# Attention and mixture-of-experts in one kernel: an order of its own for the second iteration, and down weights loaded ahead of the scatter's wait

## The chip, the cores and the metric

One core of a Trainium2 chip runs the whole kernel. The metric is the device time in microseconds (us) of one execution; lower is better. The time before is 697.52 us, the median of three runs (696.82 to 697.78).

## The reference

The input x is (2, 1024, 128) float32. It is normalised over the last axis (xn), put through a 16-head attention with heads of 64 and, beside it, through a mixture of 64 experts of which each token uses 3; the two results are multiplied and added to x.

```python
xn = _layernorm(x, axis=-1)
# attention
scores = jnp.einsum('bach,baCh->bacC', k, q)
attn = softmax(where(causal, scores, -MASK_VAL) / sqrt(64))
z = jnp.einsum('bacC,baCh->bach', attn, v)
s = jnp.einsum('aeh,bach->bce', W_O, z)
# experts: the top 3 of 64, at most 64 tokens each
top_l, top_i = jax.lax.top_k(xf @ gate_w + gate_b, K)
buf = zeros((E, C, D)).at[fe, pos].set(xf[tok], mode='drop')
h = gelu(einsum('ecd,edh->ech', buf, w1) + b1)
y = einsum('ech,ehd->ecd', h, w2) + b2
rows = y[fe, minimum(pos, C - 1)] * (fg * valid)
out = x + s * silu(sum of the rows of each token)
```

## The kernel before

**Attention.** The program is an outer loop over 8 pairs of heads (`iterations`: `body(0, "first")`, `body(1, "second")`, a hardware loop over 2 to 6 with `"mid"`, `body(7, "last")`, and a short `"end"`). An iteration has 32 steps (`ITEMS`), one for each of 2 batches, 8 row tiles of 128 and 2 heads. In step s PE computes the scores of item s (L597 to L600) into one of two banks `ps_s`, VectorE takes the row minimum (L1026), ScalarE the exponential (L766), and PE transposes the probabilities of item s - 2 (L612). Row tile i has i + 1 blocks of 128 columns, so steps 0 and 16 are short and steps 15 and 31 long.

**The misc banks.** Everything else of PE goes through two banks `ps_m`, used in strict turn. A table says after which step each use comes: `q`, `k`, `v` are projections (L554, L558) for this iteration's batch 1 or the next one's batch 0, `rsum` and `pv` and `out` finish the attention of half a batch (L640, L661, L669). Four uses belong to the experts, which are done in pairs, five pairs an iteration: `tok` transposes the 128 gathered rows of a pair (L676), `up` multiplies them by w1 (L680), `hidT` transposes the result of the gelu (L686) and `down` multiplies it by w2 (L693). The ups of one iteration have their hidT and down in the next. The tables are `FIRST`, `MIDDLE` and `FINAL`; `misc_plan` picks one, and the second iteration uses `MIDDLE` without its hidT and down. Every engine walks the same table, so each waits in the table's order.

**The scatter.** The first iteration also routes the tokens. POOL then scatters their rows to `slots` in DRAM with 48 indirect DMAs (L521); each adds 16 to `scattered`.

**SP's queue.** SP issues all other DMAs in one program order, each wait holding back all that stands behind it. `stack(b)` is 12 DMAs (L359) that lay out q and k of a batch for its scores, and needs the batch's k. `load_up(pair, e)` (L362) is four: the tokens' rows from `slots`, w1, and b1 in two halves; tok waits for all four. `load_down` (L370) is four: w2 and b2 of each expert of the pair. `load_wo` brings the output weights, `load_heads` those of q, k and v for the next pair. In the second iteration before the change SP does: `load_heads(2)`; wait for `scattered`; `load_up` 0, 1 and 2; `load_wo`; `stack(1)` once k of batch 1 is done (step 11); `load_up` 3 and 4, each after an up; five `load_down`; `stack(0)` after step 26; `load_up` of the next iteration's 0 and 1.

Of the kernel before, what the change touches and what calls it, by code (L numbers as in the profile page):

```python
# [53 lines left out]
TILES = B * S // P  # L54
ROWS = S // P
E, CAP, HID, K = 64, 64, 512, 3
# [8 lines left out]
MID_FFN, LAST_FFN = 5, 2  # L65
# [13 lines left out]
def chunk_plan():  # L79
# [22 lines left out]
FIRST = {  # L102
# [4 lines left out]
    29: [("out", 1, 0), ("out", 0, 1)], 31: [("v", 0, 1)],  # L107
}

FINAL = {  # L110
    1: [("tok", 5), ("q", 1, 0), ("rsum", 1, 1)], 3: [("tok", 6), ("pv", 1, 1), ("hidT", 0)], 4: [("up", 5)],
    5: [("hidT", 1)], 6: [("down", 0), ("q", 1, 1), ("k", 1, 0)], 7: [("down", 1), ("hidT", 2), ("hidT", 3)],
# [7 lines left out]
def misc_plan(kind):  # L120

    def has(use):
        left = use[0] in ("rsum", "pv", "out") and use[1:] == (1, 1)
        return {"second": use[0] not in ("hidT", "down"), "end": left}.get(kind, True)

    table = {"first": FIRST, "last": FINAL}.get(kind, MIDDLE)
    steps = {s: [use for use in uses if has(use)] for s, uses in table.items()}
    number = {use: n for n, use in enumerate(use for s in sorted(steps) for use in steps[s])}
    return steps, number
# [30 lines left out]
def build(nc, x, wq, wk, wv, wo, gate_w, gate_b, w1, b1, w2, b2, out):  # L160
# [6 lines left out]
    with ExitStack() as ctx:  # L167
        def sb(name, shape, dt=F32):
            return ctx.enter_context(nc.sbuf_tensor(name, shape, dt))
# [4 lines left out]
        def sem(name):  # L174
            return ctx.enter_context(nc.semaphore(name))
# [37 lines left out]
        tok = sb("tok", [P, 3, D])  # L213
# [6 lines left out]
        hidT = sb("hidT", [P, 2, HB, P])  # L220
# [56 lines left out]
        scattered = sem("scattered")  # L277
# [29 lines left out]
        def misc(p, kind, use):  # L307

            n = BEFORE[kind] + PLAN[kind][1][use]
            if kind != "mid":  # L310
                return n % 2, n // 2, n
            return n % 2, n // 2 + (p - FIRST_MID) * (USES["mid"] // 2), n + (p - FIRST_MID) * USES["mid"]
# [28 lines left out]
        def _(sp):  # L341
# [4 lines left out]
            def load_heads(pair):  # L346
                for i, w in enumerate((wq, wk, wv)):
                    sp.dma_start(w_qkv[:, i, :], w[pair, :, :]).then_inc(w_in, 16)

            def load_wo(pair):  # L350
                sp.dma_start(w_o[:, :], wo[pair, :, :]).then_inc(wo_in, 16)

            def stack(b, what="qk"):

                moves = {"q": ((q_hl, 0, 0), (q_hl, 1, 1)),
                         "k": ((k_hh, 0, 2), (k_hh, 1, 2), (k_ll, 0, 3), (k_ll, 1, 3))}
                for dst, half, i in (move for one in what for move in moves[one]):
                    for h in range(2):
                        sp.dma_start(dst[b][DH * half:DH * half + DH, h, :],  # L359
                                     parts[DH * h:DH * h + DH, i, :]).then_inc(stacked[b], 16)  # L360

            def load_up(pair, e):  # L362

                sp.dma_start(tok[:, e % 3, :], slots[bass.ds(pair * P, P), :]).then_inc(ffn_in[e], 16)
                sp.dma_start(w1_sb[:, e % 3, :, :],
                             w1[bass.ds(pair * 2, 2), :, :].rearrange("e d h -> d e h")).then_inc(ffn_in[e], 16)
                for i in range(2):
                    sp.dma_start(b1_sb[64 * i:64 * i + 64, e % 3, :],
                                 b1[bass.ds(pair * 2 + i, 1), :].to_broadcast([64, HID])).then_inc(ffn_in[e], 16)

            def load_down(pair, e):
                for i in range(2):
                    sp.dma_start(w2_sb[:, e, i, :, :].rearrange("p a b -> p (a b)"),
                                 w2[bass.ds(pair * 2 + i, 1), :, :].rearrange("e (p t) d -> (e p) (t d)", t=HB)
                                 ).then_inc(down_in[e], 16)
                    sp.dma_start(b2_sb[64 * i:64 * i + 64, e, :],
                                 b2[bass.ds(pair * 2 + i, 1), :].to_broadcast([64, D])).then_inc(down_in[e], 16)
# [17 lines left out]
            def body(p, kind):  # L395
                first_pair = (p - 1) * MID_FFN


                def number(value):
                    return value if isinstance(value, int) else sp.snap(sp.to_reg(value))  # L400

                def done(use):
                    return misc_done[misc(p, kind, use)[0]], number(misc(p, kind, use)[1] + 1)

                if kind == "end":
                    return
                scored_before = number(p * ITEMS)
                scored_half = number(p * ITEMS + ITEMS // 2)
                k_done = {(b, i): done(("k", b, i)) for b in ((0, 1) if kind != "last" else (1,)) for i in range(2)}
                own = kind in ("second", "mid")  # L410
                left = kind in ("mid", "last")
                up_done = [done(("up", e)) for e in range(MID_FFN)] if own else []
                down_done = [done(("down", e)) for e in range(MID_FFN)] if left else []
                if kind != "first":
                    out_made = number(misc(p, kind, ("out", 1, 1))[2] + 1)
                split = number(p + 1)
                stores = number(16 * (p - 1))

                if kind != "last":
                    sp.wait_ge(w_split, split)  # L420
                    load_heads(p + 1)
                if kind == "second":

                    sp.wait_ge(scattered, 16 * TILES * K)
                    load_up(0, 0)
                    load_up(1, 1)
                if own:
                    load_up(first_pair + 2, 2)

                def results_out(e):  # L430

                    if left:
                        sp.wait_ge(*down_done[e])
                        store_y(first_pair - MID_FFN + e, e)
                    if own or left and e < LAST_FFN:
                        load_down(first_pair + e, e)

                if kind == "last":
                    for e in range(LAST_FFN):
                        results_out(e)  # L440
                if kind != "first":
                    sp.wait_ge(misc_ready, out_made)
                    load_wo(p)
                if kind == "last":
                    for e in range(LAST_FFN, MID_FFN):
                        results_out(e)
                    for e in range(LAST_FFN):
                        sp.wait_ge(*done(("down", MID_FFN + e)))
                        store_y(first_pair + e, e)

                for i in range(2):
                    sp.wait_ge(*k_done[1, i])
                if kind != "first":
                    sp.wait_ge(scores_ready, scored_before)
                stack(1)
                if kind == "last":

                    sp.wait_ge(stacked[1], 192 * (p + 1))
                    sp.dma_start(x_late, x_v).then_inc(x_again, 16)
                    return  # L460
                if own:
                    for e in (3, 4):
                        sp.wait_ge(*up_done[e - 3])
                        load_up(first_pair + e, e)
                for e in range(MID_FFN):
                    results_out(e)

                for i in range(2):
                    sp.wait_ge(*k_done[0, i])
                sp.wait_ge(scores_ready, scored_half)  # L470
                if kind == "mid":

                    for e in range(MID_FFN):
                        sp.wait_ge(y_stored[e], stores)
                stack(0)
                if own:
                    for e in (0, 1):
                        sp.wait_ge(*up_done[3 + e])
                        load_up(first_pair + MID_FFN + e, e)

            def store_y(pair, e):
                sp.dma_start(results[bass.ds(pair * P, P), :], y_sb[:, e, :]).then_inc(y_stored[e], 16)
# [661 lines left out]
```

## Time and profile before

| | us |
|---|---|
| median of three runs | 697.52 |
| lowest, highest | 696.82, 697.78 |
| span of the profiled execution | 696.7 |
| PE busy | 630.2 (90%) |
| DVE busy | 443.5 (64%) |
| ACT busy | 435.8 (63%) |
| POOL busy | 100.1 (14%) |

The profiled execution is one more run of the same program; its own time is known as its span, from the first to the last instruction, and the runs' times hold in addition the little that lies around that. Busy shares are means over the whole span, so what a change in one place is worth is read from that place. In a profile's rows L12 is line 12 of the kernel before, as printed above. PE is TensorE's matmuls, DVE VectorE, ACT ScalarE, POOL GpSimd, SPq the queue of SyncE; PEclk is the clock that was granted to TensorE as a share of the full 2.4 GHz.

### The profile page before, as it was taken

To read this page: it belongs to the slowest core of one execution; us is meant where nothing else is said; L and a number is where in the kernel's file an instruction comes from. 1 tells how busy PE (TensorE), PEld (TensorE's weight loads), DVE (VectorE), ACT (ScalarE), POOL (GpSimd) and SP (SyncE) were. 2 spreads that over 40 slices of the span, in tenths; PEclk is the share of its full clock that TensorE was granted. 3 is DMA by queue.
4 is the path that set the end of the run, shared out by engine and by line. 5 is a ranking of instruction groups with operands and counts; after the bars stand their busy time and mean duration, and the time that the engine had idled before them with its cause. 6 is when DMAs were issued, how large, how long until landed. Compare 5 with 4: busy or idle time off the path is not lost.

```text
span 696.7 us, 15188 instructions
## 1 busy us (share of the span) xinstructions
PE 630.2 (90%) x4888; PEld 407.9 (59%) x4888; DVE 443.5 (64%) x834; ACT 435.8 (63%) x1032; POOL 100.1 (14%) x113
## 2 busy tenths in 40 slices
PE   3688998299999999999999999999999999998980
PEld 1555565155667756666667756666667756575540
DVE  7589574165756758475756758475756758466783
ACT  3365664256587656866587656866587756877540
POOL 2001777200000000000000000000000000017773
PEclk9699999589999999999999999999999999999995
DMA  3604140545650577145750477145750477126223
GB/s 98 205 1 99 38 119 16 149 102 172 169 177 18 129 217 212 60 115 149 191 174 18 125 231 197 57 121 145 191 172 21 124 230 189 45 82 180 52 54 83
DMA packets 66068, 85.82 MB, mean 123 GB/s; under 512 B 10280, under 2 KB 31164, under 8 KB 66032
## 3 DMA queue, kind: packets, MB, share of 16 engines
q1 hardware_dynamic: 62960, 80.84, 42.3%
q0 software_dynamic: 3072, 4.52, 2.6%
q8 instruction: 20, 0.33, 0.2%
q14 instruction: 16, 0.13, 0.1%
HBM read 53.54 MB, written 8.39 MB: 89 GB/s over the span
## 4 chain that ended last, share of the span: by engine, by line
PE 69%; POOL 12%; DVE 8%; issue 6%; DMA 2%; ACT 2%; POOLq 1%; SPq 0%; DVEq 0%; ACTq 0%
PE ps_t L612 14%; PE ps_m L661 14%; PE ps_s L597 8%; PE ps_s L598 7%; POOL slots_dram L521 6%; PE ps_m L680 5%; PE ps_m L693 5%; PE ps_m L554 4%; POOL w_sb L530 4%; PE ps_m L669 3%; PE ps_m L686 3%; PE ps_m L558 2%; POOL b_sb L530 2%; DVE row_min L1026 2%; PE ps_s L600 2%
## 5 line engine op out<-in xcount | busy, mean ns | idle before, releaser
L766 ACT ACTIVATE probs<-ps_s,row_min 128x128 f32<-128x128 f32 (+7 forms) x256 | 190.0, 742 | 221.0 <-DVE row_min L1026 218.7
L1026 DVE TENSOR_REDUCE row_min<-ps_s 128x1 f32<-128x128 f32 (+7 forms) x256 | 190.9, 754 | 58.8 <-PE ps_s L600 55.4
L612 PE MATMUL ps_t<-ident,probs 128*128 128x128 f32 x1152 | 177.9, 279 | 8.6 <-DVE probsT L1041 5.7
L612 PEld LDWEIGHTS ps_t<-ident,probs 128*128 128x128 f32 x1152 | 124.5, 142 | 32.0 <-issue 8.8
L597 PE MATMUL ps_s<-q_hl,k_hh 128*128 128x512 f16 (+3 forms) x384 | 127.7, 333 | 13.0 <-ACT probs L766 8.7
L661 PE MATMUL ps_m<-probsT,v_sb 128*64 128x512 f32 (+3 forms) x768 | 130.9, 490 | 0.3 <-ACT probsT L785 0.3
L598 PE MATMUL ps_s<-q_hl,k_ll 128*128 128x512 f16 (+3 forms) x384 | 121.8, 330 | 0.0
L785 ACT ACTIVATE probsT<-ps_t 128x128 f32<-128x128 f32 (+3 forms) x256 | 110.8, 433 | 2.6 <-PE ps_t L612 1.8
L530 POOL DMA_INDIRECT w_sb<-results_dram,from_slot x36 | 36.2, 1004 | 507.6 <-DMA results_dram<-y_sb 496.9
L661 PEld LDWEIGHTS ps_m<-probsT,v_sb 128*64 128x64 f32 x768 | 52.8, 137 | 77.6 <-issue 68.1
L1041 DVE COPY probsT<-ps_t 128x512 f32<-128x512 f32 x128 | 87.4, 683 | 6.2 <-PE ps_t L612 6.0
L901 DVE SCALAR_TENSOR_TENSOR parts<-ps_m,parts 128x512 f16<-128x512 f32 x64 | 42.1, 687 | 58.1 <-ACT parts L733 58.1
L597 PEld LDWEIGHTS ps_s<-q_hl,k_hh 128*128 128x128 f16 x384 | 38.3, 100 | 64.0 <-issue 24.0
L1070 DVE TENSOR_TENSOR z_sb<-ps_m,rec_rows 128x512 f32<-128x512 f32 x32 | 22.0, 689 | 64.4 <-PE ps_m L661 64.3
L600 PE MATMUL ps_s<-mask,ident_b 128*128 128x128 bf16 x256 | 56.8, 222 | 0.0
L521 POOL DMA_INDIRECT slots_dram<-xn,to_slot x48 | 46.8, 976 | 62.0 <-issue 62.0
L554 PE MATMUL ps_m<-xT_hl,w_hl 128*128 128x512 f16 x192 | 50.9, 395 | 2.1 <-DVE parts L901 1.3
L766 ACT ACTIVATION_READ_ACCUMULATOR probs<-ps_s,row_min 128x1 f32 x256 | 50.8, 198 | 0.0
L598 PEld LDWEIGHTS ps_s<-q_hl,k_ll 128*128 128x128 f16 x384 | 38.1, 99 | 20.8 <-issue 1.1
L733 ACT ACTIVATE parts<-ps_m 128x512 f16<-128x512 f32 x64 | 36.2, 604 | 4.8 <-PE ps_m L554 4.6
L669 PE MATMUL ps_m<-w_o,z_sb 128*128 128x128 f32 x256 | 34.4, 279 | 2.3 <-issue 2.3
L669 PEld LDWEIGHTS ps_m<-w_o,z_sb 128*128 128x128 f32 x256 | 30.9, 192 | 7.4 <-DVE tokT L1083 4.9
(94 smaller groups left out, 585.2 us busy)
## 6 DMA issues: line engine op xcount, KB each, us to landing
w_sb<-w_in SPq DMA_DIRECT2D x32, 512.0 KB, 3.7
w_sb<-w_in SPq DMA_DIRECT2D x64, 256.0 KB, 2.9
q_hl<-parts SPq DMA_DIRECT2D x64, 128.0 KB
k_hh<-parts SPq DMA_DIRECT2D x64, 128.0 KB
k_ll<-parts SPq DMA_DIRECT2D x64, 128.0 KB
b_sb<-b_in SPq DMA_DIRECT2D x64, 128.0 KB, 3.7
slots_dram<-w_sb SPq DMA_DIRECT2D x4, 512.0 KB, 4.1
tok<-slots_dram SPq DMA_DIRECT2D x32, 64.0 KB, 2.0
```

The source lines that it names most:

```text
L521: pool.indirect_dma_start(slots, bass.IndirectOffsetOnAxis(ap=to_slot[:, n:n + 1], axis=0), xn[:, t, :], None, bounds_check=E * CAP - 1, o ...
L530: pool.indirect_dma_start(gathered[t // GRP][:, t % GRP, k, :], None, results, bass.IndirectOffsetOnAxis(ap=from_slot[:, n:n + 1], axis=0) ...
L554: last = pe.matmul(ps_m[bank][:, :], w, x[:, at:at + W4], start=(m == 0), stop=(m == 2))
L597: pe.matmul(o, k_hh[b][:, h, rows], q_hl[b][:, h, cols], start=True, stop=False)
L598: last = pe.matmul(o, k_ll[b][:, h, rows], q_hl[b][:, h, cols], start=False, stop=not has_diagonal)
L612: last = pe.transpose(ps_t[n % 2][:, P * (j % GRP):P * (j % GRP) + P], probs[:, t % SLOTS, P * j:P * j + P], ident[:, :])
L661: last = pe.matmul(o[DH * h:DH * h + DH, off:W4], v_sb[b][:, j, DH * h:DH * h + DH], probsT[g][:, h, j, off:W4], start=(j == 0), stop=(j = ...
L669: last = pe.matmul(o[:, P * i:P * i + P], z_sb[:, g, P * i:P * i + P], w_o[:, :], start=True, stop=True)
L766: act.activation(probs[:, t % SLOTS, 0:n], ps_s[t % 2][:, 0:n], ACT.Exp, bias=row_min[:, t % 4:t % 4 + 1], scale=-1.0, accum_out=row_sum[: ...
L785: act.activation(probsT[g][:, h, GRP * g:i + 1, P * (i % GRP):P * (i % GRP) + P], ps_t[n % 2][:, 0:P * m].rearrange("p (a b) -> p a b", b= ...
L1026: dve.tensor_reduce(row_min[:, t % 4:t % 4 + 1], ps_s[t % 2][:, 0:P * (i + 1)], AX_X, ALU.min).then_inc(min_ready, 1)
L1041: dve.tensor_copy(probsT[1][:, h, 0:GRP, P * (i % GRP):P * (i % GRP) + P], ps_t[n % 2][:, :].rearrange("p (a b) -> p a b", b=P)).then_inc( ...
```

## The change

Three things. The second iteration gets a table of its own, `SECOND`, in which tok, up and nothing else of the experts stands, all of it from step 18 on. In SP's program the wait for the scatter goes from before `load_up` 0 to behind `stack(1)`, with `load_up` 0 to 2 behind it. And the five `load_down` of the second iteration, so far behind `load_up` 4, go ahead of that wait, directly behind `stack(1)`.

```diff
+SECOND = {
+    1: [("rsum", 1, 1)], 2: [("pv", 1, 1)], 4: [("out", 1, 1)], 5: [("q", 1, 0), ("q", 1, 1)],
...
+    16: [("out", 0, 0), ("v", 1, 1)], 17: [("rsum", 0, 1)], 18: [("tok", 0)], 19: [("tok", 1), ("up", 0)],
...
 def misc_plan(kind):
 
     def has(use):
         left = use[0] in ("rsum", "pv", "out") and use[1:] == (1, 1)
-        return {"second": use[0] not in ("hidT", "down"), "end": left}.get(kind, True)
-
-    table = {"first": FIRST, "last": FINAL}.get(kind, MIDDLE)
+        return left if kind == "end" else True
+
+    table = {"first": FIRST, "second": SECOND, "last": FINAL}.get(kind, MIDDLE)
...
                 if kind != "last":
                     sp.wait_ge(w_split, split)
                     load_heads(p + 1)
-                if kind == "second":
-
-                    sp.wait_ge(scattered, 16 * TILES * K)
-                    load_up(0, 0)
-                    load_up(1, 1)
-                if own:
+                if kind == "mid":
                     load_up(first_pair + 2, 2)
 
                 def results_out(e):
 
-                    if left:
-                        sp.wait_ge(*down_done[e])
-                        store_y(first_pair - MID_FFN + e, e)
-                    if own or left and e < LAST_FFN:
+                    sp.wait_ge(*down_done[e])
+                    store_y(first_pair - MID_FFN + e, e)
+                    if kind == "mid" or e < LAST_FFN:
                         load_down(first_pair + e, e)
...
                 stack(1)
+                if kind == "second":
+                    for e in range(MID_FFN):
+                        load_down(first_pair + e, e)
+                    sp.wait_ge(scattered, 16 * TILES * K)
+                    for e in range(3):
+                        load_up(e, e)
...
-                for e in range(MID_FFN):
-                    results_out(e)
+                if kind == "mid":
+                    for e in range(MID_FFN):
+                        results_out(e)
```

On SP's queue in the second iteration, before (`tok<-slots_dram`, `w_sb<-w_in 128x2x512` and `b_sb<-b_in 64x512` are a `load_up`; `w_sb<-w_in 128x512` and `b_sb<-b_in 64x128` half a `load_down`):

```order
L348 DMA w_qkv<-wv_in 128x128
L364 DMA tok<-slots_dram 128x128 [waits scattered]
L365 DMA w_sb<-w_in 128x2x512
L368 DMA b_sb<-b_in 64x512 x2
...
L351 DMA w_o<-wo_in 128x128 [waits misc_ready]
L359 DMA q_hl<-parts 64x1024 [waits scores_ready,misc_done1,misc_done0]
L359 DMA q_hl<-parts 64x1024 x3
L359 DMA k_hh<-parts 64x1024 x4
L359 DMA k_ll<-parts 64x1024 x4
L364 DMA tok<-slots_dram 128x128 [waits misc_done0]
```

And in the changed kernel, whose line numbers are 9 higher there:

```order
L357 DMA w_qkv<-wv_in 128x128
L360 DMA w_o<-wo_in 128x128 [waits misc_ready]
L368 DMA q_hl<-parts 64x1024 [waits scores_ready,misc_done1,misc_done0]
L368 DMA q_hl<-parts 64x1024 x3
L368 DMA k_hh<-parts 64x1024 x4
L368 DMA k_ll<-parts 64x1024 x4
L382 DMA w_sb<-w_in 128x512
L385 DMA b_sb<-b_in 64x128
...
L373 DMA tok<-slots_dram 128x128 [waits scattered]
L374 DMA w_sb<-w_in 128x2x512
L377 DMA b_sb<-b_in 64x512 x2
```

The scatter's wait with the first three `load_up` has gone from the head of the iteration's queue to behind the stack and 20 transfers of `load_down`, of which one w_sb and b_sb pair of ten is shown.

On PE, at steps 8 to 9 of the second iteration before:

```order
L612 MATMUL ps_t<-ident,probs 128x128 x4
L676 MATMUL ps_m<-ident,tok 128x128
L597 MATMUL ps_s<-q_hl,k_hh 128x512
L598 MATMUL ps_s<-q_hl,k_ll 128x512
L597 MATMUL ps_s<-q_hl,k_hh 128x128
L598 MATMUL ps_s<-q_hl,k_ll 128x128
L600 MATMUL ps_s<-mask,ident_b 128x128
L612 MATMUL ps_t<-ident,probs 128x128 x4
L676 MATMUL ps_m<-ident,tok 128x128
```

And in the changed kernel at steps 18 to 20, where the toks now stand (line numbers 10 higher):

```order
L622 MATMUL ps_t<-ident,probs 128x128
L686 MATMUL ps_m<-ident,tok 128x128
L607 MATMUL ps_s<-q_hl,k_hh 128x256
L608 MATMUL ps_s<-q_hl,k_ll 128x256
L610 MATMUL ps_s<-mask,ident_b 128x128
L622 MATMUL ps_t<-ident,probs 128x128
L686 MATMUL ps_m<-ident,tok 128x128
L690 MATMUL ps_m<-w_sb,tokT 64x512 x2
L607 MATMUL ps_s<-q_hl,k_hh 128x384
L608 MATMUL ps_s<-q_hl,k_ll 128x384
L610 MATMUL ps_s<-mask,ident_b 128x128
L622 MATMUL ps_t<-ident,probs 128x128 x2
```

The first two toks are gone from behind the transposes of steps 8 and 9 and stand behind those of steps 18 and 19, the first up with them.

## Rows read from the trace of the kernel before

**Rows 1.** Page, part 2: 40 slices of 17.4 us; busy and clock in tenths.

```profile
PE   3688998299999999999999999999999999998980
...
PEclk9699999589999999999999999999999999999995
```

**Rows 2.** Windows: second iteration, then a middle one: PE, PEld, DVE, ACT, POOL, PEclk, DMA.

```profile
104.80:194.00 89.20, 72.11 (x488) 43.93 (x489) 46.48 (x77) 44.83 (x113) 17.49 (x18) 0.89 0.46 123
194.00:272.00 78.00, 78.00 (x612) 50.53 (x611) 50.20 (x84) 53.93 (x130) 0.00 (x0) 1.00 0.51 141
```

**Rows 3.** Waits of PE from 100 to 200: total us, times, longest.

```profile
PE ps_m L676 <- DMA b_sb<-b_in: 13.2, 2, 12.0
PE ps_s L597 <- ACT probs L766: 1.9, 1, 1.9
...
PE ps_s L597 <- DMA k_ll<-parts: 1.1, 1, 1.1
```

**Rows 4.** The scatter's line: duration ns, first and last start.

```profile
L521 POOL DMA_INDIRECT slots_dram<-xn,to_slot x48: 971/971/1164, 66.4 to 126.6; - x48
```

**Rows 5.** Timeline, SP: start us, us, queue, line, transfer.

```profile
103.10 0.44 SPq L348 DMA_DIRECT2D w_qkv<-wv_in  x1
128.78 0.33 SPq L364 DMA_DIRECT2D tok<-slots_dram  x1
...
134.19 1.12 SPq L368 DMA_DIRECT2D b_sb<-b_in  x2
...
146.83 2.42 SPq L359 DMA_DIRECT2D q_hl<-parts  x4
...
151.87 3.04 SPq L359 DMA_DIRECT2D k_ll<-parts  x4
...
166.42 0.58 SPq L373 DMA_DIRECT2D w_sb<-w_in  x1
...
178.15 0.47 SPq L376 DMA_DIRECT2D b_sb<-b_in  x1
...
223.96 2.42 SPq L359 DMA_DIRECT2D q_hl<-parts  x4
```

**Rows 6.** Timeline, PE, second iteration: start us, us, line, count, idle before.

```profile
122.22 0.61 PE L612 MATMUL ps_t<-ident,probs 128*128 128x128 f32 x4
134.81 0.45 PE L676 MATMUL ps_m<-ident,tok 128*128 128x128 f32 x1 [11.98 <-DMA b_sb<-b_in]
...
138.46 0.45 PE L676 MATMUL ps_m<-ident,tok 128*128 128x128 f32 x1 [1.17 <-DMA b_sb<-b_in]
...
144.76 0.38 PE L597 MATMUL ps_s<-q_hl,k_hh 128*128 128x512 f16 x1
...
152.36 1.08 PE L680 MATMUL ps_m<-w_sb,tokT 128*64 128x512 f32 x4
...
162.36 0.27 PE L676 MATMUL ps_m<-ident,tok 128*128 128x128 f32 x1
...
163.96 0.39 PE L612 MATMUL ps_t<-ident,probs 128*128 128x128 f32 x2
...
169.17 5.81 PE L661 MATMUL ps_m<-probsT,v_sb 128*64 128x512 f32 x32
```

**Rows 7.** Timeline, PE, a middle iteration, steps 9 to 11.

```profile
214.43 0.38 PE L597 MATMUL ps_s<-q_hl,k_hh 128*128 128x512 f16 x1
...
215.48 0.27 PE L676 MATMUL ps_m<-ident,tok 128*128 128x128 f32 x1
...
217.29 0.38 PE L597 MATMUL ps_s<-q_hl,k_hh 128*128 128x512 f16 x1
...
218.54 0.65 PE L686 MATMUL ps_m<-ident,hid 128*128 128x128 f32 x4
219.03 0.38 PE L597 MATMUL ps_s<-q_hl,k_hh 128*128 128x512 f16 x1
```

**Rows 8.** Windows at the end of the down loads: as rows 2.

```profile
180.00:182.00 2.00, 2.00 (x17) 1.40 (x16) 1.66 (x3) 0.89 (x2) 0.00 (x0) 1.00 0.26 94
```

More of the change, by code:

```diff
@@ L108 @@
 }
+SECOND = {
+    1: [("rsum", 1, 1)], 2: [("pv", 1, 1)], 4: [("out", 1, 1)], 5: [("q", 1, 0), ("q", 1, 1)],
+    11: [("k", 1, 0), ("k", 1, 1)], 13: [("v", 1, 0)], 14: [("rsum", 0, 0)], 15: [("pv", 0, 0)],
+    16: [("out", 0, 0), ("v", 1, 1)], 17: [("rsum", 0, 1)], 18: [("tok", 0)], 19: [("tok", 1), ("up", 0)],
[3 rows of a table added]
+}
 FINAL = {
```

3 rows, old and new, of the table SECOND are left out of this document.

## The prediction

> **What bounds the kernel now.** I read the page's slices first [rows 1]: PE is at 9 tenths almost everywhere, apart from the start, the end and the eighth slice (122 to 139 us), where it falls to 2 while its granted clock falls to 5 tenths. Then the stretches [rows 2]: the second iteration (104.8 to 194.0) takes 89.2 us with PE busy for 72.1 of them, a middle iteration takes 78.0 and is all PE. So the program is bound by PE, and the second iteration holds the one large hole. The waits of PE in it come next [rows 3]: 13.2 us in two waits on a DMA of L368, the last transfer of `load_up`, the longest 12.0; the others are 1.9 on an exponential and 1.1 on the stacked keys. POOL's 48 scatters explain the hole: the last starts at 126.6 [rows 4], SP starts the first `load_up` at 128.78 [rows 5], having issued nothing since 103.5, and tok 0, placed at step 8, is reached by PE at 122.83 (122.22 + 0.61) and starts at 134.81 [rows 6].
>
> Two intervals matter below. From SP's first issue of a `load_up` to the tok that needs it: 134.81 - 128.78 = 6.03 us. The second tok follows 3.65 later (138.46), though SP's issues are 2.2 apart (three `load_up` in 134.19 + 1.12 - 128.78 = 6.5 us [rows 5]): the transfers set that pace. PE's end of step 20, with tok 0 to 2 and up 0 and 1 done, is at 163.96 + 0.22 = about 164.2 [rows 6]. In the changed order the same work is done by the end of step 20 as well, so the change is worth the shift of that moment.
>
> **PE's part of the change.** Tok 0, tok 1 and up 0 leave steps 8, 9 and 14 and come at steps 18, 19 and 19; tok 2 and up 1 go from step 19 to 20, up 2 from 25 to 22. Nothing is added or dropped: five toks, five ups, before as after. Cost of the work itself 0; what counts is when tok 0 is reached and when its rows are there.
>
> **PE's arrival.** Steps 9 to 11 come straight after 122.83. A middle iteration takes from its step 9 (214.43) to SP's first stack DMA (223.96) 9.5 us, of which 2.3 are FFN work that the second iteration lacks (tok, down, two hidT; [rows 5, 7]): 7.2 us, so stack 1 would start at 130.0. In the second iteration before, the same steps ran at the low clock: 134.81 to 146.83 is 12.0, less a wait of 1.17 and two toks of 0.24 (from a tok to PE's next start at the low clock): 10.4, so 133.2. The truth lies between: without FFN work between them PE meets the exponentials (it waited 1.91 for one just ahead of step 8, and the clock in the record drops at 122.9, which it may do again). I take 131.5, the middle. From step 12 (144.76) to tok 2's place (162.36) before took 17.6 us, less up 0 (1.0) and step 19's scores and transpose (0.4): 16.2 to the end of step 18. From step 12 at about 129.6 PE reaches tok 0 at 146, or 147 with a short wait for stack 1 (1.1 in the one case [rows 3]).
>
> **SP's queue, where the change turns.** After it, SP loads w_o for the iteration without the scatter's wait: 0.6 us of issue, hidden, since SP has nothing to do then. Then come stack 1 and then all 20 transfers of `load_down`, and only behind them the scatter's wait and `load_up` 0 to 2. Scattered rows are no longer the issue (there by 128.8). SP's own issue is: stack 1 takes 151.87 + 3.04 - 146.83 = 8.1; the 20 down transfers 178.15 + 0.47 - 166.42 = 12.2 [rows 5]. So `load_up` 0 is first issued at 131.5 + 8.1 + 12.2 = 151.8, and tok 0 starts 6.03 later, at 157.8; the DMA engines still work off the down weights for some 2 us after SP's last issue of them (share 0.26 in 180 to 182 [rows 8]), for which I add 0.4: **158.2**. PE has been there since 146 or 147. The 12 us wait is not removed, it moves ten steps on, from the scatter to SP's queue. No down weight is needed before the third iteration, so their early place buys nothing.
>
> **The sum.** Tok 0 at 158.2; step 19 at the low clock 0.8; tok 1 not before 158.2 + 3.65 = 161.85 (a wait of 2.6 where it was 1.17, since step 19 is a short one); tok 1 0.24; up 0, 1.0 to its successor's start at full clock (row of 1.08 [rows 6]) and 2.0 at the low one; step 20, 0.62 at full, 1.25 at low; tok 2 0.24; up 1 1.8. End of step 20: 167.4, against 164.2. **+3.2 us.** After it the same work follows: `load_up` 3 and 4 are issued at about 165 and 168 and wanted at steps 25 and 29, 13 us and more later; stack 0 waits for step 26 as before. The clock comes back at about the same distance from the waking, so it is paid once in both. Against the profiled span this makes 696.7 + 3.2 = 699.9; the runs' median lies 0.8 above that span, so 700.7.
>
> The Trainium skill (DMA: Bandwidth & Descriptors, section Rules for kernel authors) says to issue a DMA early, compute meanwhile and wait on its semaphore late, as the fixed setup cost then overlaps. By that rule alone the down loads would be free, and the change a gain; what that would give is the first rival. The trace speaks for the queue instead: the 12.2 us are SP's own, one issue after another, and what stands behind them waits.
>
> **Bounds.** Start of stack 1: 130.0 to 133.2, worked out above, -1.5 and +1.7. The 20 down issues: at the shortest rows of single issues (0.44 and 0.47 [rows 5], gaps of 0.05) 10.1, so -2.1; an upper end of 13.5, as a single issue can take 0.8 more, +1.3. Landing: 6.0 to 7.5, -0.4 and +1.1. All low: 700.7 - 4.0 = 696.7; all high: 700.7 + 4.1 = 704.8. Within 0.2% (1.4 us) a measurement of this kernel can't tell it from no change; that is 696.1 to 698.9.
>
> **Rivals.**
> 1. *The wait really goes* (faster). If the down issues cost the queue little, or `load_up` 0 gets out otherwise, tok 0's rows are there at 131.5 + 8.1 + 6.0 = 145.6, just ahead of PE. Then 13.15 us of waits and 3.6 us of low clock (7.2 busy us at half speed after 134.81) are gone: 697.5 - 16.8 = 680.7. It decides from the point where `load_up` 0 is issued before 148.6, 3.2 ahead of my figure. For it: the hole before is real, and PE is otherwise full. Against it: SP's order, and even the shortest issues bring 131.5 + 8.1 + 10.1 = 149.7. Chance 0.11, taking in half-way cases between 681 and 696.
> 2. *A draw.* Stack 1 at 130.0 and the down issues in 11.5: tok 0 at 130.0 + 8.1 + 11.5 + 6.4 = 156.0, the end of step 20 9.2 later as in the sum, 165.2, so 698.5, within 0.2%. It needs both to be short. Chance 0.14.
> 3. *The low clock lasts longer.* Here the second wait (2.6 us) comes soon after the waking, and if the clock stays down until the prob-value product of step 23, the 5 us of full-clock work from 164.2 to 169.2 [rows 6] take 10: 705.7; if it lasts through that product (5.8 more) 711. The Trainium skill (TensorE: Matmul & The Clock Gate, section What's actually happening) says that activity releases the throttle and that idling is what puts it back; by it a broken start is slower to recover, and the sum would come to this rival's 705.7. Before, a wait of 1.17 us after the waking went with 8.4 us at the low level. Chance 0.12.
> 4. *My forecast*: the wait moves to tok 0 at step 18, 698.9 to 704.8. Chance 0.63.
>
> That the change doesn't do what it says: it does put down loads and w_o ahead of the wait, but the loads have no reader that was late.
>
> **Numbers.** Forecast 700.7. Slower by over 0.2%: 0.63 + 0.12 = 0.75; within: 0.14; faster: 0.11. The range takes in the forecast, nearly all of the draw and rival 3's nearer figure: 697.0 to 706.5, which leaves out rival 1, the far end of rival 3 and a little of the draw, less than 2 in 10.
>
> **What would show it.** In the trace of the changed kernel: no wait of PE at step 8 or 9; SP's stack 1 at 130 to 133; the down loads straight behind it, for about 12 us; the first tok's load at about 152; PE waiting 10 to 12 us at tok on a DMA of the b1 line, from about 147 to 158, then again 2 to 3 us; the low clock after it rather than at 134; middle iterations of 78.0 as before. Wrong if the wait at tok is under 8 us or absent, if SP's stack 1 starts outside 130 to 133.2, or if a middle iteration changes its length.

## The result: 0.7% slower, the wait moved and did not go

| | us |
|---|---|
| before, median of 4 runs | 697.42 (696.82 to 697.78) |
| changed, median of 4 runs | 702.80 (701.86 to 703.04) |
| ratio, 95% interval | 1.0070 (1.0056 to 1.0085) |
| span of the changed kernel's profiled execution, its own time | 700.1, 701.86 |

The change costs 5.4 us. The forecast was 700.7 with a range of 697.0 to 706.5. The page of the changed kernel, to be held against [rows 1]: the hole of the eighth slice is now in the ninth (4 tenths) and the tenth (7).

```profile
span 700.1 us, 15188 instructions
...
PE   4688998847999999999999999999999999998980
...
PEclk9989999987999999999999999999999999999996
```

SP's timeline (start us, us, queue, line, transfer; answers to [rows 5]):

```profile
116.08 0.33 SPq L360 DMA_DIRECT2D w_o<-wo_in  x1
131.47 2.39 SPq L368 DMA_DIRECT2D q_hl<-parts  x4
...
137.55 2.79 SPq L368 DMA_DIRECT2D k_ll<-parts  x4
140.40 0.58 SPq L382 DMA_DIRECT2D w_sb<-w_in  x1
...
151.41 0.48 SPq L385 DMA_DIRECT2D b_sb<-b_in  x1
151.93 0.58 SPq L373 DMA_DIRECT2D tok<-slots_dram  x1
```

Load_wo goes out at 116.08. Stack 1 starts at 131.47 and ends at 140.34, the 20 down transfers fill SP from 140.40 to 151.89 without a gap, and right behind them, at 151.93, comes the first token load. The scatter's wait holds nothing any more; SP itself is late. Between 116.4 and 131.47 SP issues nothing.

PE's timeline (start us, us, line, count, in brackets the idle time before it and what ended it; answers to [rows 6]):

```profile
122.11 0.61 PE L622 MATMUL ps_t<-ident,probs 128*128 128x128 f32 x4
122.55 0.39 PE L607 MATMUL ps_s<-q_hl,k_hh 128*128 128x512 f16 x1
...
133.15 1.15 PE L622 MATMUL ps_t<-ident,probs 128*128 128x128 f32 x6 [1.60 <-DVE probsT L1051]
...
158.88 0.45 PE L686 MATMUL ps_m<-ident,tok 128*128 128x128 f32 x1 [11.48 <-DMA b_sb<-b_in]
...
161.64 0.45 PE L686 MATMUL ps_m<-ident,tok 128*128 128x128 f32 x1 [1.57 <-DMA b_sb<-b_in]
162.01 1.98 PE L690 MATMUL ps_m<-w_sb,tokT 128*64 128x512 f32 x4
...
165.39 1.08 PE L690 MATMUL ps_m<-w_sb,tokT 128*64 128x512 f32 x4
166.40 0.34 PE L607 MATMUL ps_s<-q_hl,k_hh 128*128 128x384 f16 x1
...
169.92 1.08 PE L690 MATMUL ps_m<-w_sb,tokT 128*64 128x512 f32 x4 [0.62 <-DVE parts L911]
```

Step 9 follows step 8 without a wait (122.11, 122.55). PE does steps 9 to 18 and then waits 11.48 us at tok 0 and 1.57 at tok 1, where it was 11.98 and 1.17. Step 20 ends at 166.40, against 164.2.

```profile
PE ps_m L686 <- DMA b_sb<-b_in: 13.0, 2, 11.5
...
PE ps_t L622 <- DVE probsT L1051: 2.2, 3, 1.6
PE ps_t L622 <- ACT probsT L795: 1.7, 3, 0.9
...
PE ps_m L690 <- DVE parts L911: 0.6, 1, 0.6
```

The waits of PE (us in total, times, longest; [rows 3] before) say the same, 13.0 at the toks where it was 13.2, and something more: 1.7 on ScalarE's copies of the transposed probabilities have come up, and the wait of 0.3 on VectorE at step 23 (before, at 168.42) is now one of 0.6 at step 22, ahead of up 2. Without the experts' work between them, steps 9 to 17 run against the other engines: PE waits 0.34 and 0.94 us for ScalarE at step 10 and 1.60 for VectorE at step 13, where it was 1.27. The clock fell with the new wait and came back about 6 us after its end, where it took 8.4 before (windows of 4 us; PEclk is the third number from the end):

```profile
149.00:153.00 4.00, 0.00 (x0) 0.00 (x0) 0.00 (x0) 0.00 (x0) 0.00 (x0) 0.83 0.83 236
...
157.00:161.00 4.00, 1.19 (x5) 0.74 (x5) 0.72 (x2) 0.65 (x4) 0.00 (x0) 0.50 1.06 272
...
165.00:169.00 4.00, 4.00 (x23) 1.80 (x22) 2.02 (x5) 2.23 (x7) 0.00 (x0) 0.96 0.40 117
```

The changed kernel had a second, shorter spell at the low level in this execution, at about 134 to 138, right behind the wait of 1.60 us at step 13. A scores matmul of 512 columns, 0.39 us at 122.55, takes 0.63 in it:

```profile
135.00 0.63 PE L607 MATMUL ps_s<-q_hl,k_hh 128*128 128x512 f16 x1
```

It cost the time nothing here: whatever PE loses before tok 0, it waits less there.

**From the trace to the medians.** The shift is 2.2 us at the end of step 20 and 2.8 in the first middle iteration (stack 1 starts at 226.79, before at 223.96). The 0.6 between them are waits of the new order: 0.31 more on VectorE ahead of up 2 (0.62 for 0.31) and 0.46 on ScalarE at step 26 (183.12), of which closer spacing elsewhere gives some 0.2 back. At the start of the last output stores it is 2.75 (677.74, now 680.49), so no middle iteration changed. The last sum of gathered rows waits a little longer for its gather; 0.5 of that is one gather that took POOL 1.52 us (682.34), where none of the last ones took more than 1.13 before (VectorE, the row of before first, then the changed kernel's):

```profile
688.65 0.88 DVE L997 TENSOR_SCALAR xn<-w_sb,gate 128x128 f32<-128x128 f32 x4 [7.02 <-DMA w_sb<-results_dram,from_slot]
```
```profile
692.06 0.87 DVE L1007 TENSOR_SCALAR xn<-w_sb,gate 128x128 f32<-128x128 f32 x4 [7.71 <-DMA w_sb<-results_dram,from_slot]
```

That makes 3.4 us between the two spans. The remaining 2.0 is, but for rounding, the choice of the executions: in every later run a run's time is its span plus 1.7 to 1.9, so the profiled execution of before (696.7) took about 698.5, 1.0 above its median, and that of the changed kernel took 701.86, 0.9 below its own.

### The profile page after: what moved, and what is told of

Same layout as the page of the kernel before. It is cut to its first block, busy times and chain, and to the rows that moved or that the text cites. A ratio compares the mean times of both kernels' runs of the same rounds, so it can differ in the third digit from the quotient of the medians.

```text
span 700.1 us, 15188 instructions
## 1 busy us (share of the span) xinstructions
PE 634.0 (91%) x4888; PEld 409.3 (58%) x4888; DVE 443.5 (63%) x834; ACT 436.1 (62%) x1032; POOL 100.5 (14%) x113
## 4 chain that ended last, share of the span: by engine, by line
PE 70%; DVE 9%; POOL 6%; issue 5%; SPq 4%; ACT 3%; DMA 2%; POOLq 0%; DVEq 0%; ACTq 0%
PE ps_m L671 15%; PE ps_t L622 14%; PE ps_s L607 8%; PE ps_s L608 7%; PE ps_m L690 5%; PE ps_m L703 5%; PE ps_m L564 4%; POOL w_sb L540 4%; PE ps_m L679 3%; PE ps_m L696 3%; DVE row_min L1036 2%; SPq L368 2%; PE ps_m L568 2%; POOL b_sb L540 2%; PE ps_s L610 2%
## 5 line engine op out<-in xcount | busy, mean ns | idle before, releaser
L690 PE MATMUL ps_m<-w_sb,tokT 128*64 128x512 f32 x128 | 35.4, 632 | 0.6 <-DVE parts L911 0.6
```

Source lines behind the costliest of these rows:

```text
L690: last = pe.matmul(o[64 * i:64 * i + 64, :], tokT[:, e % 2, 64 * i:64 * i + 64], w1_sb[:, e % 3, i, :], start=True, stop=True)
```

## The experiments

All ran beside the kernel before on the same chip; ratios are to it. The kernel before had medians of 698.32 (first four), 697.57 (next four) and 698.45 (last two), its single runs lying between 695.75 and 700.16.

| kernel | median us | ratio, 95% interval |
|---|---|---|
| e1_down_last | 689.57 | 0.9879 (0.9856 to 0.9902) |
| e2_down_idle | 688.21 | 0.9862 (0.9842 to 0.9881) |
| e3_down_two | 694.93 | 0.9958 (0.9944 to 0.9973) |
| e4_table_only | 693.03 | 0.9929 (0.9911 to 0.9947) |
| e7_changed_again | 701.92 | 1.0067 (1.0043 to 1.0090) |
| e5_w1_early | 686.06 | 0.9837 (0.9812 to 0.9861) |
| e6_toks_13 | 688.59 | 0.9869 (0.9845 to 0.9892) |
| e8_filler | 703.79 | 1.0084 (1.0058 to 1.0110) |
| e9_filler_twice | 702.87 | 1.0069 (1.0054 to 1.0084) |
| e10_old_table | 694.04 | 0.9940 (0.9926 to 0.9954) |

My theory: the down loads in SP's queue hold up the token loads. The rivals: the new table itself costs, or the traffic does, or the low clock does.

### e1_down_last: the down loads behind load_up 4 again

```diff
                 stack(1)
                 if kind == "second":
-                    for e in range(MID_FFN):
-                        load_down(first_pair + e, e)
                     sp.wait_ge(scattered, 16 * TILES * K)
...
+                if kind == "second":
+                    for e in range(0, MID_FFN):
+                        load_down(first_pair + e, e)
                 if kind == "mid":
```

> The changed kernel with one part undone: the five load_down stand behind load_up 4 again, so that behind stack 1 come the scatter's wait and load_up 0 to 2. Queue theory (the down issues of 11.5 us stand in front of the token loads): load_up 0 is issued at about 140.4 instead of 151.9, tok 0 starts at about 147 without a long wait, tok 1 waits 2 to 3 us as its transfer follows 3.65 us later, the clock stays up, and the time is about 687 (684 to 690). Rival (the table is what costs: experts' work bunched in the later half holds up PE, VectorE or the clock): little is won back, 699 or more, and the wait at tok 0 stays.

689.57, 13 us under the changed kernel and 8.7 under the one before. SP's first token load and PE's toks:

```profile
139.98 0.58 SPq L373 DMA_DIRECT2D tok<-slots_dram  x1
```
```profile
146.85 0.27 PE L687 MATMUL ps_m<-ident,tok 128*128 128x128 f32 x1
...
149.50 0.30 PE L687 MATMUL ps_m<-ident,tok 128*128 128x128 f32 x1 [2.00 <-DMA b_sb<-b_in]
```

Load_up 0 goes out 12 us earlier, tok 0 starts at 146.85 with no wait before it, as PE reaches it, and the toks behind wait 2.0 and 0.69. One part undone takes the loss back and turns it into a gain: the early down loads are the cause. It is 2.6 above the 687 expected, inside the range of 684 to 690.

### e3_down_two: two of the five ahead, three behind

```diff
                 if kind == "second":
-                    for e in range(MID_FFN):
+                    for e in range(2):
                         load_down(first_pair + e, e)
...
+                if kind == "second":
+                    for e in range(2, MID_FFN):
+                        load_down(first_pair + e, e)
```

> The changed kernel with two of the five load_down ahead of the scatter's wait and three behind load_up 4. Queue theory: 3 x 2.3 = 6.9 us less ahead of load_up 0, issued at 145.0, tok 0 at 152.0, PE waits 4.5 to 5 us; the time is 7 us less than the changed kernel's, 696, and up to 2 less again if the clock falls for a shorter time. Rival (any early down load costs, or none does): near 703 or near 687.

```profile
144.72 0.58 SPq L373 DMA_DIRECT2D tok<-slots_dram  x1
```
```profile
150.39 0.30 PE L689 MATMUL ps_m<-ident,tok 128*128 128x128 f32 x1 [3.58 <-DMA b_sb<-b_in]
...
153.19 0.45 PE L689 MATMUL ps_m<-ident,tok 128*128 128x128 f32 x1 [2.11 <-DMA b_sb<-b_in]
```

The time follows the dose. With none, two and five `load_down` ahead, load_up 0 goes out at 139.98, 144.72 and 151.93, and the medians are 689.57, 694.93 and 702.80: 5.4 us for the first 4.7 of delay and 7.9 for the next 7.2. Tok 0 came earlier than expected (150.39, not 152.0), as the first load landed 5.7 us after its issue.

### e2_down_idle: the down loads still earlier, where SP was idle

```diff
                     sp.wait_ge(misc_ready, out_made)
                     load_wo(p)
+                if kind == "second":
+                    for e in range(MID_FFN):
+                        load_down(first_pair + e, e)
...
                 if kind == "second":
-                    for e in range(MID_FFN):
-                        load_down(first_pair + e, e)
                     sp.wait_ge(scattered, 16 * TILES * K)
```

> The changed kernel with the five load_down moved further ahead, behind load_wo, where SP had nothing to issue from 116.4 to 131.5. Queue theory: they take 116.4 to about 128, stack 1 starts at 131.5 as before, load_up 0 at 140.4, and the time is that of the kernel with the down loads last, about 687. Rival (the traffic of the down weights costs, wherever it stands ahead of the token loads): the scatter or the token loads are late, the time nearer to 700.

```profile
116.18 0.44 SPq L382 DMA_DIRECT2D w_sb<-w_in  x1
...
131.20 2.42 SPq L368 DMA_DIRECT2D q_hl<-parts  x4
...
140.14 0.58 SPq L373 DMA_DIRECT2D tok<-slots_dram  x1
```

688.21. The same 20 transfers ahead of the same wait, only ahead of stack 1 too: they take 116.18 to 127.64, stack 1 starts at 131.20 as before, and load_up 0 at 140.14. The bytes are the same as in the changed kernel, so moving them does not cost some 14 us between the two; the place in the queue decides. What the traffic adds where it runs right ahead of the token loads is small: from load_up 0's issue to tok 0 the changed kernel takes 6.95 us (151.93 to 158.88), the kernel before 6.03 and e3 5.67. It stands beside e1 within their ranges.

### e4_table_only: the new table, SP's order of before

```diff
                     load_heads(p + 1)
+                if kind == "second":
+                    sp.wait_ge(scattered, 16 * TILES * K)
+                    for e in range(3):
+                        load_up(e, e)
```

(with the down loads behind load_up 4, as in e1)

> The table SECOND alone: SP's order is the one of the kernel before, with the scatter's wait and load_up 0 to 2 ahead of load_wo and stack 1, and load_down behind load_up 4. Queue theory: the wait for the scatter now holds stack 1: it is issued at about 136 to 144, PE waits some 4 us for the stacked keys at step 16, none at the toks; about 688 (685 to 691). Rival (the table costs): 697 or more.

```profile
148.03 0.29 PE L608 MATMUL ps_s<-q_hl,k_hh 128*128 128x128 f16 x1 [7.58 <-DMA k_ll<-parts]
...
154.43 0.27 PE L687 MATMUL ps_m<-ident,tok 128*128 128x128 f32 x1
```

693.03, 5.3 under the kernel before, so the table does not cost by itself. But 5 us over what I expected: the wait at step 16 is 7.58 us, not 4, as stack 1, issued at 136.22 to 144.57 behind three load_up, landed at about 148, and PE had reached step 16 at 140.4, earlier than I had reckoned. The clock fell too (0.53 in 145 to 149, windows of 4 us).

### e10_old_table: SP's order of e5 with the old table

```diff
-    table = {"first": FIRST, "second": SECOND, "last": FINAL}.get(kind, MIDDLE)
+    table = {"first": FIRST, "second": OLD_SECOND, "last": FINAL}.get(kind, MIDDLE)
```

(`OLD_SECOND` is `MIDDLE` without hidT and down; the rest is e5_w1_early, below)

> SP's order of e5_w1_early (w1, b1 and the down weights ahead, only the token loads behind the scatter) with the table of the kernel before, tok 0 at step 8. If both parts are needed: PE still waits at step 8 for the scatter, from 122.5 until the token rows land at about 131, 8 to 8.5 us instead of 12, tok 1 no longer waits, the clock falls; 697.6 - 4 - 1.2 = 692.4, some 6 us over e5_w1_early. Rival (SP's order alone gives all): 686 to 688. Rival (the table alone matters): 697.

```profile
133.25 0.45 PE L699 MATMUL ps_m<-ident,tok 128*128 128x128 f32 x1 [10.62 <-DMA tok<-slots_dram]
```
```profile
131.38 1.29 SPq L375 DMA_DIRECT2D tok<-slots_dram  x3
```
```profile
127.45 0.97 POOL L544 DMA_INDIRECT slots_dram<-xn,to_slot  x1 [0.30 <-issue]
```

694.04: each half alone wins 4 to 5 us (e10, e4), both together 11.5 (e5). The wait at step 8 is 10.62 us, more than the 8 to 8.5 expected, since SP could issue the token loads only 3.9 us after the start of the last scatter. Before, it was 2.2 (126.6 to 128.78 [rows 4, 5]).

### e5_w1_early: only the token rows behind the scatter

```diff
                     load_heads(p + 1)
+                if kind == "second":
+                    sp.wait_ge(routed, 1)
+                    for e in range(3):
+                        load_w1(e, e)
...
                     load_wo(p)
                 if kind == "second":
                     for e in range(MID_FFN):
                         load_down(first_pair + e, e)
+                    sp.wait_ge(scattered, 16 * TILES * K)
+                    for e in range(3):
+                        load_tok(e, e)
```

(on e2; `load_up` is cut into `load_tok`, its first DMA, and `load_w1`, the other three; nothing stands behind stack 1 any more)

> On the kernel with the down loads at SP's idle place: w1 and b1 of the first three pairs are loaded at the head of the second iteration, behind a wait for the routing, and only the three token loads wait for the scatter, now ahead of stack 1. Queue theory: nothing of SP's queue is late any more; the waits of 2.1 us at tok 1 and 2 go, the time is 2 us less than with e2_down_idle, about 686. Rival (traffic of 2.5 MB of w1 and b1 beside the scatter slows the scatter or the stack): no gain, or a wait at step 16.

```profile
130.46 1.29 SPq L373 DMA_DIRECT2D tok<-slots_dram  x3
131.86 2.41 SPq L368 DMA_DIRECT2D q_hl<-parts  x4
```
```profile
132.76 1.16 PE L633 MATMUL ps_t<-ident,probs 128*128 128x128 f32 x6 [1.60 <-DVE probsT L1062]
...
147.05 0.27 PE L697 MATMUL ps_m<-ident,tok 128*128 128x128 f32 x1
...
147.91 1.08 PE L701 MATMUL ps_m<-w_sb,tokT 128*64 128x512 f32 x4
```

686.06, the fastest kernel of the study, 16 us under the changed one. No tok waits any more. The token loads go out at 130.46, 4.2 us after the last scatter's start (126.25), where the kernel before took 2.2, so the scatter lands some 2 us later with the down weights moving beside it; stack 1 starts 0.4 to 0.7 later and PE waits 0.15 us for it at step 16. What is left are mainly waits on the other engines: 1.60 on VectorE at 132.76, 0.94 on ScalarE at step 10 and 0.62 on VectorE ahead of up 2.

### e6_toks_13: toks 0 and 1 and up 0 back into steps 13 and 14

```diff
-    13: [("v", 1, 0)], 14: [("rsum", 0, 0)], 15: [("pv", 0, 0)],
+    13: [("v", 1, 0), ("tok", 0)], 14: [("rsum", 0, 0), ("tok", 1), ("up", 0)], 15: [("pv", 0, 0)],
```

> As e5_w1_early, with tok 0 at step 13 and tok 1 and up 0 at step 14, where PE waits for VectorE and ScalarE (about 2 us in steps 12 to 15 of e2_down_idle). If work of the experts fills such waits: 0.5 to 1.5 us less than e5_w1_early, about 685. Rival: those waits end by VectorE's own work, to which the copies of tok and the addition of up 0 add 1.3 us, so no gain or 0.5 us more.

```profile
132.04 1.15 PE L633 MATMUL ps_t<-ident,probs 128*128 128x128 f32 x6 [1.60 <-DVE probsT L1062]
...
138.32 1.73 PE L701 MATMUL ps_m<-w_sb,tokT 128*64 128x512 f32 x4 [2.10 <-ACT rec_rows L842]
```

688.59, 2.5 over e5: neither gain nor the 0.5 of the rival. The wait of 1.60 on VectorE at step 13 stays, and up 0 adds one of 2.10 on ScalarE's rec_rows: behind rsum and tok 1 in the turn of the two misc banks it needs rsum's bank back. The clock fell behind it too (0.70 in 137 to 141). Filling holes with moved work made a new one.

### e7_changed_again: the size of the loss

> The changed kernel itself once more, beside the kernel before, for the size of the loss: the traces put it at 2.8 us up to the last iteration, the medians at 5.4, with runs of the kernel before spread over 2.3 us. Queue theory: 2.5 to 4.5 us slower. Rival (something beside the second iteration costs as well): 5 us or more, and a difference at another place in the trace.

701.92 against 697.57, 4.4 us by the medians, and 1.0067 agrees with 1.0070. The output stores start at 680.12, 2.4 after those of before, and the span is 699.6. So the place is the second iteration, and the size is 4 to 5 us by the medians and 2.4 to 3.4 by the traces. I had put "5 or more" as the mark of a second cause; there is none in the trace. One thing differs although it is the same program. The wait of 1.60 us at step 13 is there again, but this time the clock stayed at full level behind it, where it fell before:

```profile
133.00:137.00 4.00, 3.76 (x35) 3.06 (x36) 2.67 (x4) 2.68 (x7) 0.00 (x0) 1.00 0.89 204
```

PE reached step 15 1.65 us sooner (136.94, in the first profile 138.59), then waited 1.30 us for stack 1 at step 16, and came to tok 0 at 147.64 against 147.40.

### e8_filler and e9_filler_twice: the price of the low clock

```diff
                     if what == "tok":
+                        if kind == "second" and own == 0:
+                            for _ in range(50):
+                                pe.matmul(o[:, :], xT_hl[:, 0, 0:P], xT_hl[:, 0, 0:W4], start=True, stop=True)
                         pe.wait_ge(ffn_in[e], 64 * p)
```

(e9: `own < 2`, with 50 ahead of tok 0 and 11 ahead of tok 1)

> The changed kernel with 50 more matmuls of 512 columns ahead of tok 0's wait, whose results are overwritten; by a scores matmul's spacing of 0.216 us they take 10.8 us and fit into the wait of 11.5. They only keep PE at work. If the low clock after the wait costs what its rows say (step 18 to 20 in 7.5 us, with 1.6 of wait, against about 3.6 at full clock), tok 0 starts at 158.9 as before, the clock is 1.0 from there, and the time is 1.5 to 2.5 us less than the changed kernel's. Rival (the clock plays no part, or the matmuls come too late for tok 0): the same time or more.

```profile
158.59 0.33 PE L689 MATMUL ps_m<-ident,tok 128*128 128x128 f32 x1 [1.98 <-DMA b_sb<-b_in]
...
162.12 0.45 PE L689 MATMUL ps_m<-ident,tok 128*128 128x128 f32 x1 [2.81 <-DMA b_sb<-b_in]
162.50 1.98 PE L693 MATMUL ps_m<-w_sb,tokT 128*64 128x512 f32 x4
```

With 50 matmuls the clock is full when tok 0 starts (1.00 in 157 to 161), but tok 1 waits 2.81 us and up 0 runs at the low clock again (1.98). 703.79, no gain (e7, the changed kernel beside it, had 701.92): the transfers set the pace, and PE's faster step 19 only waited longer. So e9 covered that wait too.

> The changed kernel with filler matmuls ahead of both late toks, 50 ahead of tok 0 and 11 (2.4 us) ahead of tok 1, as with the 50 alone the clock fell behind tok 1's wait of 2.81 us. If the low clock has a price of its own: now it stays at 1.0 through steps 18 to 20, up 0 takes 1.0 instead of 1.9 us, and the time is 1 to 2 us under the changed kernel's 701.9 to 702.8. Rival (what looks like its price is covered by the transfers, as tok 2 is then waited for): tok 2 starts at 164.3 or later and less than 0.7 us is won.

```profile
146.57 10.96 PE L687 MATMUL ps_m<-xT_hl 128*128 128x512 f16 x50
158.56 0.33 PE L689 MATMUL ps_m<-ident,tok 128*128 128x128 f32 x1 [1.04 <-DMA b_sb<-b_in]
...
161.49 0.27 PE L689 MATMUL ps_m<-ident,tok 128*128 128x128 f32 x1
...
163.86 0.30 PE L689 MATMUL ps_m<-ident,tok 128*128 128x128 f32 x1 [0.38 <-DMA b_sb<-b_in]
164.09 1.08 PE L693 MATMUL ps_m<-w_sb,tokT 128*64 128x512 f32 x4
```

The clock now stays at 1.0, up 0 takes 1.08, and from tok 0 to the end of up 1 there are 6.5 us (158.56 to 165.1) where the changed kernel needs 7.5 (158.88 to 166.40). In the time nothing of it shows: 702.87, 1.0069. The low clock's price at this place is 1 us by the trace, at the edge of what the runs can tell (the interval is 0.3% wide). Whether that 1 us is won in the median stays open.

## Why the prediction came out

**PE's arrival: the number right, in part by luck.** Stack 1 was put at 131.5, the middle between two bounds 3.2 us apart, and started at 131.47. For the way from step 12 to tok 0 I had 129.6 and 16.2 us, or a little more with a short wait for stack 1; it was 129.09 and 18.3 (to 147.40, which is 158.88 - 11.48). The 1.1 us that I took for that short wait belong to stack 0, at 104.84. What really lay in between was the low spell at 134 to 138 in one execution and a wait of 1.30 for stack 1 in the other (e7). The start of stack 1 enters the sum; PE's arrival at tok 0 does not, as PE is there some 11 us too early either way.

**SP's queue: the mechanism right, two sizes off that cancel.** Stack 8.1 (8.9 measured), 20 down transfers 12.2 (11.5), load_up 0 at 151.8 (151.93). In e7 the two were 7.9 and 12.0. Tok 0 came at 158.88 and not at 158.2, since its load_up took 6.95 us where I had 6.4. e1, e3 and e2 show the cause: none, two, five down loads ahead, or the same ones in SP's idle time.

**Up 1's clock: too low.** Step 20 ended at 166.40, not 167.4: +2.2 where I had +3.2. Most of it, 0.8, is up 1: I had 1.8 us for it, at the low level for most of its time, as in the kernel before the low clock lasted 8.4 us from the waking. The clock came back about 6 us after the waking and up 1 took 1.01 us (165.39 to 166.40). The pace between the two toks was also too slow, 3.65 for the 2.76 measured, but tok 0 was 0.7 late, so that tok 1 came at 161.64 for 161.85, only 0.2 early.

**"After it the same work follows": wrong by 0.6.** Behind step 20 PE waits 0.31 us more for VectorE ahead of up 2 and 0.46 for ScalarE at step 26. Both waits are in e1 to e5 as well, all of which have `SECOND`; e10 with the old table has 0.30 in place of the 0.62 ahead of up 2. I had priced the table's moves at nothing.

**The frame: wrong by 1.9.** I took the median to lie 0.8 above the profiled span, which put a run's own overhead and the run's place among its fellows in one number. A run is 1.75 above its span, and the profiled one of before was 1.0 above its median. The forecast of 700.7 is 2.1 under the measured 702.8; the terms named account for it: -1.0 (step 20), +0.6 (the waits behind it), +0.6 (the last gather) and +1.9 (which executions were profiled). So the forecast lies close partly because terms of both signs were left out.

**The clock: "paid once in both" did not hold.** Behind the long wait it was paid once, and for a shorter time than before, as above; rival 3's longer spell did not come. But the profiled execution of the changed kernel paid a second time at 134 to 138, a spell that I had not foreseen and that cost nothing only because PE had time there. The Trainium skill (TensorE: Matmul & The Clock Gate, section What's actually happening) says that activity releases the throttle. That agrees with e9, where the filler kept the granted clock at 1.00; it makes no gain where transfers set the pace.

**Rival 1's price: too large.** It gave 680.7 for a wait that really goes. e5 has no wait at any tok and takes 686.06. By the traces it wins 12.9 us (output stores at 664.83, before 677.74), not 16.8. Waits on the other engines took the place of a part of the stall: 0.34, 0.94 and 1.60 us in steps 10 to 13 (before, 1.27 there), and the 0.6 behind step 20. The low clock came in e5 too (0.65 in 133 to 137), but behind it PE still had to wait 0.15 us for stack 1, so at full clock it would mostly have waited longer there. The Trainium skill (DMA: Bandwidth & Descriptors, section Rules for kernel authors) says to issue a DMA early and to wait on it late. This agrees with e2 and e5. In the change the early loads cost 5 us, as early has to mean as well: not ahead of the queue's next urgent transfer, but in time in which the queue has nothing to do.

## What to carry to other kernels

Price a moved load at its issue time in the queue it moves through, and ask what stands behind it: 20 transfers of 0.57 us each made a 12 us wait, though all their data was needed an iteration later. The idle stretch of the queue (here 116.4 to 131.5) is where early loads belong, and a wait for data should have behind it only what needs that data (token rows, not w1 and b1 with them). And a wait that goes exposes the next limit, so a stall's whole length is the ceiling of the gain and not its size: 11.5 of 16.8 us here.

## What the runs showed of the hardware

- 2.9 MB of down weights moving while POOL scatters (in e5 a DMA share of 0.75 to 0.89 in 117 to 129) left POOL's own pace unchanged (last scatter at 126.25). But SP could issue the token loads, which wait for all scatters to land, only 4.2 us after the last scatter's start in e5, 3.9 in e10 and 3.7 in e6, where it was 2.2 in the kernel before and in e4, without that traffic.

```profile
121.00:125.00 4.00, 3.54 (x27) 2.32 (x27) 2.12 (x4) 3.71 (x10) 2.94 (x4) 1.00 0.89 286
```

- SP's 20 transfers took 11.3 to 12.2 us wherever they stood: behind a stack (140.40 to 151.89), in the queue's idle time (116.18 to 127.64), or behind load_up 4 (157.88 to 169.20 in e1; 12.2 in the kernel before).
- The clock also fell with waits much shorter than 12 us: in e3, with 3.58 and 2.11 us at tok 0 and 1, and in e8, with 1.98 and 2.81, up 0 took 1.98 us behind them as in the changed kernel.
- Behind one and the same wait, 1.60 us on VectorE at step 13, the clock fell in some executions and not in others: in 133 to 137 the granted clock was 0.70 in the changed kernel and 1.00 in e7, the same program; it was 0.67, 0.65 and 0.63 in e1, e5 and e9 and 1.00 in e2, e3 and e8.
